# The router of the expert layers: transposed tokens as the stationary side, three of four tiles normalised on ScalarE

### What does this kernel compute?

```python
def _L0_ffn_ref(x, Wr, br, W_up, b_up, W_down, b_down):   # x: layer-normed tokens
    E = 8
    k = n_tok // E
    xf = x.reshape(n_tok, h)
    logits = xf @ Wr + br                     # 4096 x 256 by 256 x 8
    Sm = jax.nn.softmax(logits, axis=-1)
    G_t, idx_t = jax.lax.top_k(Sm.T, k)       # each expert takes its 512 best tokens
    ...
```

### What was edited?

The product is turned round: each transposed 128x128 block of tokens is the stationary side and the router weights (8 columns) move, so the logits come out by token, straight into the tile that the softmax reads. The copy by expert, its PSUM tile and the turn back to tokens are gone. VectorE normalises one tile of four; ScalarE normalises the other three, as scale times x plus an offset, for which VectorE turns the sign of the mean and GpSimd multiplies it by the reciprocal root. The router's weights and bias have a semaphore of their own, ahead of the other constants. The copy of x to its scratch in DRAM is issued once the last chunk has landed.

```diff
@@ -1614,6 +1616,7 @@
         EXP_STEPS = [64, 32, 16, 8, 4, 2, 1]
         MANTISSA = 23
         PARTS = TILES // CT
+        DVE_TILES = 1
         x = sb("x", [P, TILES, DIM])
         rows = sb("rows", [P, TILES, ROW])
         stats = sb("ln_stats", [P, TILES, 6])
@@ -1634,7 +1637,8 @@
         tokt4 = sb("tokt4", [P, ET, EC], BF16)
         iota_row = sb("iota_row", [P, P])
         xT = sb("xT", [P, 2, CT, KC, P])
-        by_expert = sb("by_expert", [EXPERTS, 2, CT, P])
+        minus_mean = sb("ln_minus_mean", [P, TILES])
+        offset = sb("ln_offset", [P, TILES])
         logit = sb("logit", [P, TILES, EXPERTS])
         top = sb("top", [P, TILES])
         probT = sb("probT", [P, 2 * P])
@@ -1657,10 +1661,10 @@
         psT = ps("psT", [P, 2, CT, KC, P])
         psR = ps("psR", [P, TILES, EXPERTS])
         psC = ps("psC", [P, 512])
-        psE = ps("psE", [P, 2, CT, P])
 
         chunk_in = [sem(f"chunk_in{n}") for n in range(PARTS)]
         ident_in = sem("ident_in")
+        router_in = sem("router_in")
         const_in = sem("const_in")
         const_ready = sem("const_ready")
         numbers_ready = sem("numbers_ready")
@@ -1668,13 +1672,14 @@
         stats_waited = sem("stats_waited")
         aggr_ready = sem("aggr_ready")
         var_ready = sem("var_ready")
+        mean_turned = sem("mean_turned")
         rstd_ready = sem("rstd_ready")
+        offset_ready = sem("offset_ready")
         xn_ready = sem("xn_ready")
+        act_xn_ready = sem("act_xn_ready")
         transposed = sem("transposed")
         xT_ready = sem("xT_ready")
         routed = sem("routed")
-        by_expert_done = sem("by_expert_done")
-        by_expert_ready = sem("by_expert_ready")
         shifted = sem("shifted")
         exp_ready = sem("exp_ready")
         step_done = sem("dve_step")
@@ -1702,10 +1707,14 @@
 
             for n in range(PARTS):
                 load(n)
+            if copies:
+
+                sp.wait_ge(chunk_in[PARTS - 1], 16)
             for to, source in copies:
                 sp.dma_start(to, source).then_inc(copied, 16)
             sp.wait_ge(rows_ready, 1)
             sp.wait_ge(xn_ready, PARTS)
+            sp.wait_ge(act_xn_ready, PARTS)
             sp.dma_start(rows_dram.rearrange("(t p) r -> p t r", p=P), rows[:, :, :]).then_inc(rows_out, 16)
             if copies:
                 sp.wait_ge(copied, 16 * len(copies))
@@ -1723,10 +1732,11 @@
                 dve.wait_ge(aggr_ready, (n + 1) * CT)
                 part = slice(n * CT, (n + 1) * CT)
                 nc.vector.tensor_scalar(var_eps[:, part], aggr[:, part, 1], LN_EPS, None, ALU.add).then_inc(var_ready, 1)
+                nc.vector.tensor_scalar(minus_mean[:, part], aggr[:, part, 0], -1.0, None, ALU.mult).then_inc(mean_turned, 1)
 
             def normalise(n):
                 dve.wait_ge(rstd_ready, n + 1)
-                for t in range(n * CT, (n + 1) * CT):
+                for t in range(n * CT, n * CT + DVE_TILES):
                     last = nc.vector.tensor_scalar(rows[:, t, 0:DIM], x[:, t, :], aggr[:, t, 0:1], rstd[:, t:t + 1],
                                                    ALU.subtract, ALU.mult)
                 last.then_inc(xn_ready, 1)
@@ -1741,7 +1751,8 @@
                 statistics(n)
                 normalise(n - 1)
             normalise(PARTS - 1)
-            dve.wait_ge(const_in, 16 * 8)
+            dve.wait_ge(router_in, 16 * 2)
+            dve.wait_ge(const_in, 16 * 6)
             nc.vector.tensor_scalar(tri_less[:, :], tri_sb[:, :], -1.0, None, ALU.add).then_inc(const_ready, 1)
             nc.vector.tensor_copy(same_bf[:, :], same[:, :]).then_inc(const_ready, 1)
             link = chain(dve, step_done)
@@ -1833,73 +1844,75 @@
                 part = slice(n * CT, (n + 1) * CT)
                 pool.wait_ge(var_ready, n + 1)
                 nc.gpsimd.tensor_tensor(rstd[:, part], var_eps[:, part], minus_half[:, part], ALU.pow).then_inc(rstd_ready, 1)
+                pool.wait_ge(mean_turned, n + 1)
+                pool.wait_ge(rstd_ready, n + 1)
+                nc.gpsimd.tensor_tensor(offset[:, part], minus_mean[:, part], rstd[:, part], ALU.mult).then_inc(offset_ready, 1)
 
         @block.scalar
         def _(act):
+            def normalise(n):
+                act.wait_ge(chunk_in[n], 16)
+                act.wait_ge(offset_ready, n + 1)
+                for t in range(n * CT + DVE_TILES, (n + 1) * CT):
+                    last = nc.scalar.activation(rows[:, t, 0:DIM], x[:, t, :], ACT.Identity, bias=offset[:, t:t + 1], scale=rstd[:, t:t + 1])
+                last.then_inc(act_xn_ready, 1)
+
             def copy_tokens(n):
                 act.wait_ge(transposed, n + 1)
+                if n >= 2:
+                    act.wait_ge(routed, n - 1)
                 nc.scalar.copy(xT[:, n % 2], psT[:, n % 2]).then_inc(xT_ready, 1)
 
 
             if ident is not None:
                 nc.scalar.dma_start(g.ident[:, :], ident).then_inc(ident_in, 16)
-            for dst, src in ((wr[:, :, :], w_r.rearrange("(c p) e -> p c e", p=P)), (br[:, :], b_r.partition_broadcast(P)),
-                             (tri_sb[:, :], tri), (same[:, :], same_expert),
+            nc.scalar.dma_start(wr[:, :, :], w_r.rearrange("(c p) e -> p c e", p=P)).then_inc(router_in, 16)
+            nc.scalar.dma_start(br[:, :], b_r.partition_broadcast(P)).then_inc(router_in, 16)
+            for dst, src in ((tri_sb[:, :], tri), (same[:, :], same_expert),
                              (segment[:, :], seg.partition_broadcast(P)), (tokp[:, :], tok_p),
                              (iota_row[:, :], iota128.partition_broadcast(P)),
                              (tokt[:, :, :].rearrange("p e t -> p (e t)"), tok_t.partition_broadcast(P))):
                 nc.scalar.dma_start(dst, src).then_inc(const_in, 16)
-            copy_tokens(0)
+            normalise(0)
             for n in range(PARTS):
                 if n + 1 < PARTS:
-                    copy_tokens(n + 1)
-                act.wait_ge(by_expert_done, n + 1)
-                if n >= 2:
-                    act.wait_ge(routed, n - 1)
-                nc.scalar.copy(by_expert[:, n % 2], psE[0:EXPERTS, n % 2]).then_inc(by_expert_ready, 1)
+                    normalise(n + 1)
+                copy_tokens(n)
             act.wait_ge(shifted, 1)
             nc.scalar.activation(logit[:, :, :], logit[:, :, :], ACT.Exp).then_inc(exp_ready, 1)
             act.wait_ge(prob_ready, 1)
             nc.scalar.copy(rows[:, :, DIM:ROW], logit[:, :, :]).then_inc(rows_ready, 1)
-            act.wait_ge(const_in, 16 * 8)
+            act.wait_ge(const_in, 16 * 6)
             nc.scalar.copy(tokt4[:, :, :], tokt[:, :, :].rearrange("p e t -> p (e t)").unsqueeze(2).broadcast_to([P, ET, EC]))
             nc.scalar.copy(g.numbers[:, :, :], iota_row[:, :].unsqueeze(2).broadcast_to([P, P, TILES])).then_inc(numbers_ready, 1)
 
         @block.tensor
         def _(pe):
-            def transposes(n, slot):
+            def transposes(n):
                 pe.wait_ge(xn_ready, n + 1)
+                if n >= 2:
+                    pe.wait_ge(xT_ready, n - 1)
+                for k in range(CT):
+                    if k == DVE_TILES:
+                        pe.wait_ge(act_xn_ready, n + 1)
+                    for c in range(KC):
+                        last = nc.tensor.transpose(psT[:, n % 2, k, c, :], rows[:, n * CT + k, c * P:(c + 1) * P], g.ident[:, :])
+                last.then_inc(transposed, 1)
+
+            def product(n):
+                pe.wait_ge(xT_ready, n + 1)
                 for k in range(CT):
                     for c in range(KC):
-                        last = nc.tensor.transpose(psT[:, slot, k, c, :], rows[:, n * CT + k, c * P:(c + 1) * P], g.ident[:, :])
-                last.then_inc(transposed, 1)
-
-            def to_tokens(n):
-
-                pe.wait_ge(by_expert_ready, n + 1)
-                for k in range(CT):
-                    last = nc.tensor.transpose(psR[:, n * CT + k, :], by_expert[:, n % 2, k, :], g.ident[0:EXPERTS, 0:EXPERTS])
+                        last = nc.tensor.matmul(psR[:, n * CT + k, :], xT[:, n % 2, k, c, :], wr[:, c, :], start=c == 0, stop=c == KC - 1)
                 last.then_inc(routed, 1)
 
             pe.wait_ge(ident_in, 16)
-            transposes(0, 0)
-            pe.wait_ge(const_in, 16 * 8)
+            transposes(0)
+            pe.wait_ge(router_in, 16 * 2)
             for n in range(PARTS):
-                slot = n % 2
                 if n + 1 < PARTS:
-                    if n >= 1:
-
-                        pe.wait_ge(xT_ready, n)
-                    transposes(n + 1, 1 - slot)
-                pe.wait_ge(xT_ready, n + 1)
-                if n >= 2:
-                    pe.wait_ge(by_expert_ready, n - 1)
-                for c in range(KC):
-                    last = nc.tensor.matmul(psE[0:EXPERTS, slot], wr[:, c, :], xT[:, slot, :, c, :], start=c == 0, stop=c == KC - 1)
```

(6 more changed lines are left out.)

### What did one profiled run look like?

One profiled execution on the slowest core, in us unless ns is written; L12 is line 12 of the kernel. 1 busy time (PEld: TensorE's weight loads), 2 busy tenths in 40 slices (PEclk: granted clock), 3 DMA queues, 4 the chain that ended last, 5 costly groups with the idle time before them and its releaser, 6 DMA issues. The chain is left out here.

```text
span 3471.4 us, 111852 instructions
## 1 busy us (share of the span) xinstructions
PE 3108.5 (90%) x44820; PEld 1903.1 (55%) x44820; DVE 2620.7 (75%) x5568; ACT 2123.4 (61%) x3201; POOL 1072.2 (31%) x1362
## 2 busy tenths in 40 slices
PE   4796899999999999999999999999974896888879
PEld 1574555555655555656555565555542675544436
DVE  6784878888688788787887868878867784366665
ACT  2231578878588788767887858878852232254533
POOL 1532433333333333333333333323320533200014
PEclk7797999999999999999999999999986798988979
DMA  4433000000000000000000000000012433000001
GB/s 155 118 64 63 1 3 3 2 2 4 15 3 2 2 3 2 4 15 4 2 2 2 4 3 3 2 3 2 2 43 85 109 59 85 1 1 0 0 1 49
DMA packets 74537, 79.48 MB, mean 23 GB/s; under 512 B 14608, under 2 KB 69312, under 8 KB 74304
## 3 DMA queue, kind: packets, MB, share of 16 engines
q1 hardware_dynamic: 53696, 57.42, 5.2%
q0 software_dynamic: 12288, 17.05, 3.0%
q10 hardware_dynamic: 8384, 2.67, 0.4%
HBM read 51.68 MB, written 29.62 MB: 23 GB/s over the span
## 5 line engine op out<-in xcount | busy, mean ns | idle before, releaser
L1068 PE MATMUL at_logits<-at_k_hi,at_q_hi 128*128 128x512 f16 x2048 | 781.5, 382 | 28.7 <-issue 15.6
L939 ACT ACTIVATE at_p_full<-at_logits,at_nmax,at_iscale 128x1024 f32<-128x1024 f32 x512 | 616.6, 1204 | 304.1 <-DVE at_nmax L672 297.5
L1068 PE MATMUL at_logits<-at_k_lo,at_q_hi 128*128 128x512 f16 x2048 | 777.0, 379 | 0.0
L1068 PE MATMUL at_logits<-at_k_hi,at_q_lo 128*128 128x512 f16 x2048 | 776.7, 379 | 0.0
L879 POOL TENSOR_TENSOR at_q_lo<-at_q_full,at_q_hi 128x256 f16<-128x256 f32 x512 | 343.8, 671 | 1162.2 <-DVE at_q_hi L661 1157.8
L685 DVE SCALAR_TENSOR_TENSOR at_p_lo<-at_p_full,at_rsum,at_p_hi 128x1024 f16<-128x1024 f32 x512 | 657.0, 1283 | 9.4 <-ACT at_p_hi L945 6.6
L945 ACT ACTIVATE at_p_hi<-at_p_full,at_rsum 128x1024 f16<-128x1024 f32 x512 | 597.1, 1166 | 11.9 <-DVE at_rsum L680 11.9
L949 ACT COPY at_a<-at_mixed 128x512 f32 (+1 forms) x1024 | 543.5, 585 | 13.9 <-PE at_mixed L1084 13.9
L667 DVE TENSOR_REDUCE at_top<-at_logits 128x1 f32<-128x512 f32 x512 | 353.0, 689 | 212.7 <-PE at_logits L1068 176.6
L1080 PEld LDWEIGHTS at_mixed<-at_wp_hi,at_p_hi 64*128 64x128 f16 x8192 | 357.7, 95 | 235.9 <-ACT at_a L949 185.2
L1080 PE MATMUL at_mixed<-at_wp_hi,at_p_hi 64*128 64x64 f16 x8192 | 418.1, 191 | 15.4 <-ACT at_a L949 11.0
(11 more groups left out here) (300 smaller groups left out, 4632.4 us busy)
## 6 DMA issues: line engine op xcount, KB each, us to landing
moe_x_wdown<-in_W_down SPq DMA_DIRECT2D x16, 640.0 KB
rows_scratch<-moe_r_rows SPq DMA_DIRECT2D x2, 4224.0 KB, 14.5
moe_x_wup<-in_W_up SPq DMA_DIRECT2D x8, 682.0 KB, 4.9
moe_r_x<-in_x SPq DMA_DIRECT2D x8, 512.0 KB, 11.1
at_x<-x_scratch SPq DMA_DIRECT2D x4, 1024.0 KB, 5.5
x_scratch<-at_x SPq DMA_DIRECT2D x32, 128.0 KB, 1.7
moe_r_x<-x_scratch SPq DMA_DIRECT2D x8, 512.0 KB, 10.5
last_x_residual<-x_scratch SPq DMA_DIRECT2D x8, 512.0 KB, 9.4
```

The source lines that it names most:

```text
L939: nc.scalar.activation(p_full[:, slot % 2, :], psL[:, slot % 2, :], ACT.Exp, bias=nmax[:, slot:slot + 1], scale=iscale[:, 0:1], accum_out= ...
L1068: last = nc.tensor.matmul(psL[:, slot % 2, keys], left[:, slot, c, :], right[:, c, keys], start=k == 0, stop=k == 5)
```

### How fast was the old version?

| what | before |
|---|---|
| time, median of three runs | 3470.99 us (3469.85 to 3471.18) |
| the profiled execution's own time | 3473.23 us |
| its span in the trace | 3471.4 us |
| TensorE busy | 3108.5 us (90%) |
| VectorE busy | 2620.7 us (75%) |
| ScalarE busy | 2123.4 us (61%) |
| GpSimd busy | 1072.2 us (31%) |
| logits of the first router first read | 42.69 us |
| logits of the second router first read (its first load is issued at 2591.20 us) | 2633.41 us |

### What was expected?

TensorE was taken to bound the router. Earlier transposes (1.5 to 2.5 us), shorter chunks (1.2 us) and the dropped copy and turn (about 1 us) were summed to about 5 us a router, giving 3461 us, range 3450 to 3470.

### Faster or slower?

The kernel now needs 0.61% more time.

The kernel became slower, by less than 1%: 3494.64 us median of six runs (3483.59 to 3496.07) against 3471.09 us (3469.85 to 3476.97) in the same comparison, a ratio of 1.0061 with a 95% interval of 1.0051 to 1.0071. The profiled execution of the changed kernel took 3492.66 us, with a span of 3490.9 us.

The account below looks back on a forecast made before the run.

Parts of the forecast that it names:

- TensorE bounds the router, and its wait for the last constant, tokt, delays it: First router: TensorE sets the end, its second chunk held until 14.97 us; second transposes come 1.5 to 2.5 us earlier.
- A chunk of 3.0 us: Router chunk on TensorE: transposes in 1.03 us, product about 2.0 us at 120 to 129 ns a record, against 3.18 before.
- The nearest row: Profile row used to price the new product: 8-column bf16 matmuls, 16.6 us / 256 = 65 ns each.
- The strongest way to be slower: Router product: f32 loads at 0.2 us, chunk 4.2 us, each router about 2 us later, 3475 us; chance of slower 0.12.
- The sums: Both routers: earlier start, shorter chunks (1.2 us), and copy and turn gone (about 1 us) give about 5 us each.
- VectorE and ScalarE at about 2.4 us a chunk, not the limit: Router normalisation: VectorE loses 1.1 us a chunk, ScalarE gains as much; TensorE stays the limit by a little.
- The search after the logits: Threshold search after the router: a chain starting with the logits that simply moves forward; no separate size given.

### Why was the prediction wrong?

The main cause of the measured outcome: with the product turned round, TensorE stays at 1.2 GHz through both routers, because the wide product that the change took out (512 token columns moving against stationary weights) was what kept its clock at 2.4 GHz. At the lower clock the unchanged transposes take 1.74 us a chunk instead of 1.03 us and the new product 3.28 us instead of the 1.71 us that it takes at the higher one; a chunk is 5.01 us instead of 3.18 us, and each router's logits come 9.0 us later. That is 18 of the 19.5 us of the profiled span. With the product alone put back the kernel took 3466.91 us beside 3470.57 us for the kernel before; with the product alone turned round in the kernel before it took 3495.03 us. In a run of the changed kernel with unused wide matmuls ahead of each router, the clock was up as the second router's products began: the same loop ran at 2.61 us a chunk until it fell, and at 5.01 us after that. With two more unused wide matmuls after each tile's product the clock stayed up to the end of that router, and a chunk took 4.05 us although it does more work.

- **TensorE bounds the router, and its wait for the last constant, tokt, delays it.** Right. The first product, right behind the second chunk's transposes, starts 2.08 us earlier; 1.5 to 2.5 us was forecast for those transposes. With the wide product kept this brings the logits 4.0 us forward in the first router and 2.7 us in the second.
- **A chunk of 3.0 us: eight transposes in 1.03 us, and eight f32 matmuls, 16 records in the trace, at 120 to 129 ns each.** This step failed. The 129 ns came from transposes that ran at the raised clock, and the clock was kept there by the 512-column product that the change removes. At the raised clock the price was even too high (107 ns a record, in the run with wide matmuls ahead); at the clock that the changed kernel has, it is 205 ns, and the transposes go up with it, to 218 ns each. The forecast took a duration from the trace and left behind the condition under which it was measured. At the raised clock the new chunk, 2.61 us, beats the forecast, so it is the clock and not the new product's work that turned the gain into a loss.
- **The nearest row, matmuls of 8 columns in bf16 at 65 ns.** It was no bound for f32. Its first 32 records took 2.19 us, 68 ns each, where the granted clock was 0.50 (95 to 100 us in the kernel before); the f32 record takes 205 ns at that clock, three times as long.
- **The strongest way to be slower: f32 loads at 0.2 us, 3475 us.** This was the way to lose if each f32 weight load took 0.2 us. The size of the record was right by coincidence, for the reason was wrong: two of the four loads from which the 0.2 us was read, at 125.01 us, ran at a granted clock of 1.00, where the new product's records follow each other at 107 ns. Priced as a property of the load, it left the transposes at 1.03 us and gave 4.2 us a chunk; as a property of the clock it slows both, and gives 5.0 us.
- **The sums.** The forecast gain of about 5 us a router is a little more than its terms: 1.5 to 2.5 us for the earlier start, 1.2 us for shorter chunks and 1 us for the copy and turn that are gone at the end make 3.7 to 4.7 us. The way to lose with f32 loads at 0.2 us was added up too low: seven chunks about 1.0 us longer each, less the same earlier start and the same 1 us at the end, make 3.6 to 4.6 us a router and not 2 us, so 3478 to 3480 us.
- **VectorE and ScalarE at about 2.4 us a chunk, not the limit.** Right: VectorE takes 2.32 us a chunk (17.19 to 19.51 us in the changed kernel) and ScalarE 2.40 us (13.31 to 15.71 us), less than TensorE at either clock; VectorE's last tile is done at 25.87 us, 26 us ahead of the logits. The search after the logits simply moved with them, as forecast, only in the other direction.

The Trainium skill, in "TensorE: Matmul & The Clock Gate" (What's actually happening), says that the array's default state is throttled and that activity releases the throttle. The traces agree for the loop with the wide product, in which the clock goes from 0.50 to 1.00 in the second router of the kernel before. They also show that a TensorE shown as busy all the time need not release it: after the change it is busy 5.00 us of 5.00 us windows at 0.50. The Trainium skill says on the same page, "TensorE: Matmul & The Clock Gate" (Part 4: PE-mode transpose), that the raised clock doesn't engage for transposes, which don't count as busy in the same way. Here the measurement decides otherwise. With the wide product put back into the changed kernel and no extra matmuls, the first router's first product ran at the raised pace (1.81 us, from 14.81 to 16.62 us, as in the later chunks) when TensorE had done nothing but 16 transposes, the last 14 of them in 3.06 us at the slow pace. In the run with wide matmuls ahead the clock rose from 0.50 to 1.00 at about 2616.8 us, when TensorE had done nothing since its wait for data but the transposes of the first two chunks. It is the 8-column product, then, that this case shows not to hold the clock.

What stays open: in one router of each of these two runs the clock was up by the end of the first transposes, in the changed kernel it wasn't, and the runs don't tell why. One of six runs of the changed kernel took 3483.59 us, 11 us below the median, without a trace to say whether one of its routers had the raised clock. The medians lie 23.6 us apart, 4 us more than the two profiled spans, and no trace shows where those 4 us are.

### What carries over to other kernels?

A duration read from a trace holds for the clock of its stretch; before you price new TensorE work by it, ask whether the change removes the work that raised that clock. Turning a product so that the thin side moves swaps streamed columns for weight loads: the arithmetic is the same, and busy time still reads full, but in this kernel the clock fell to half and took the unchanged transposes with it. The sign to look for is an instruction that no line of the change touches and that got slower, then the granted clock of its window.

### What did the runs show of the hardware that was not expected?

- TensorE's busy share doesn't tell its clock: 5.00 us of 5.00 us busy at 0.50 after the change, and at 1.00 before it.
- A raised clock was lost without any idle time: with wide matmuls ahead of the second router it was 1.00 at 2617 us and 0.50 at 2624 us, and TensorE worked all through on transposes and 8-column products. With wide matmuls between those products as well it stayed at 1.00 until the logits at 2645.78 us.
- The granted clock reads 1.00 over the first router of the changed kernel, where eight transposes take 1.74 us, the length that goes with 0.50 in the second router. In the first router the durations are the witness, not the column:

```profile
30.00:35.00 5.00, 5.00 (x27) 5.00 (x25) 0.00 (x0) 2.49 (x4) 0.00 (x0) 1.00 0.38 131
```
